# Routing of a top-2 mixture of experts: doubling prefix sums, float32r lists in four chunks, gate weights gathered with the rows

### Which function is being tuned?

```python
h = h_norm * gamma[:, None, :] + beta[:, None, :]
h_flat = h.reshape(-1, D)                                   # 2048 x 256
probs = jax.nn.softmax(h_flat @ router_w, axis=-1)          # 8 experts
gates, idx = jax.lax.top_k(probs, TOPK)                     # 2 of 8
gates = gates / gates.sum(-1, keepdims=True)
combine = jnp.zeros((N, E), h_flat.dtype).at[jnp.arange(N)[:, None], idx].add(gates)
hid = jax.nn.relu(jnp.einsum('nd,edf->nef', h_flat, exp_w1) + exp_b1)   # FF = 1024
eout = jnp.einsum('nef,efd->ned', hid, exp_w2) + exp_b2
y = jnp.einsum('ned,ne->nd', eout, combine)
return x + y.reshape(x.shape)
```

### What was edited?

Routing and the expert stage's gates are written anew. The prefix sum over 16 tiles is made by four adds at distances 1, 2, 4 and 8, and the one over the experts by three, both in buffers padded with zeros. The one-hot matrices become float32r, are written in four chunks, and give the lists of tokens alone. The gates are put into a table of 8 columns for each token, which is stored beside its row in DRAM and gathered with it; in each slot two VectorE steps pick the column of the slot's expert. The stores of the rows and of the output are issued in another order, and so are the first steps of the expert stage.

```diff
-        hs = [sb(f"hs{k}", [P, 2, D])[:] for k in range(2)]
+        hs = [sb(f"hs{k}", [P, 2, D + NE])[:] for k in range(2)]
+        gates = sb("gates", [P, WB, 2])
+        gate_e = sb("gate_e", [P, WB, 2, NE])
-        h_rows = nc.dram_tensor("h_rows", [N, D], F32, kind="Internal").ap()
+        h_rows = nc.dram_tensor("h_rows", [N, D + NE], F32, kind="Internal").ap()
...
-            for q in range(4):
-                sp.wait_ge(row_ev, 2 * q + 2)
-                load(rows_view[:, 4 * q:4 * q + 4, :], HR[q], st_h)
-            load(out[0:N, :].rearrange("(t p) d -> p t d", p=P), XR, st_y)
+            out_view = out[0:N, :].rearrange("(t p) d -> p t d", p=P)
+            for b in range(B):
+                sp.wait_ge(EV["n3"], 2 * b + 2)
+                load(out_view[:, QT * b:QT * (b + 1), :], XR[:, QT * b:QT * (b + 1), :], st_y)
+                for q in range(2 * b, 2 * b + 2):
+                    sp.wait_ge(row_ev, 2 * q + 2)
+                    load(rows_view[:, 4 * q:4 * q + 4, 0:D], HR[q], st_h)
+            sp.wait_ge(w8_done, 1)
+            load(rows_view[:, :, D:D + NE], w8, st_h)
...
                     pool.wait_ge(hst_mm, n + 3)
+                    pool.wait_ge(hst_ev, n + 3)
                     pool.sem_inc(turn["pool"], 1)
                     gather(k % 2)
...
             for k in range(2):
-                pe.wait_ge(pick_done, k + 1)
                 for t in range(NT):
-                    last = mm(ps[:, 2, 0:2 * NHALF], lane[:, k, t, :], pick[:, k, t, :, :].rearrange("p w s -> p (w s)"),
-                              start=k + t == 0, stop=k == 1 and t == NT - 1)
+                    if t % (NT // 2) == 0:
+                        pe.wait_ge(pick_done, 2 * k + t // (NT // 2) + 1)
+                    last = mm(ps[:, 2, 0:NHALF], lane[:, k, t, :], pick[:, k, t, :], start=k + t == 0,
+                              stop=k == 1 and t == NT - 1)
             last.then_inc(list_mm, 1)
...
             rows_in(0, 0)
+            layer1(0, 0)
             rows_in(1, 1)
-            layer1(0, 0)
...
-            for k in range(2):
-                link(tt(gate[:, k, :], pm[:, :, k], row16b, ALU.mult))
+            link(tt(gate, pm[:, :, 0:2].rearrange("p t k -> p k t"),
+                    row16b.rearrange("p (o t) -> p o t", o=1).to_broadcast((P, 2, NT)), ALU.mult))
...
-            for k in range(2):
-                link(tt(oh[k], experts, pif[:, :, k:k + 1].to_broadcast((P, NT, NE)), ALU.is_equal))
-            tt(oh[2], oh[0], oh[1], ALU.add).then_inc(oh_done, 1)
+            link(tt(oh[:, 0:2, :, :], cst(C_IOTA, NE).rearrange("p (a o e) -> p a o e", a=1, o=1).to_broadcast((P, 2, NT, NE)),
+                    pif.rearrange("p t (k o) -> p k t o", o=1).to_broadcast((P, 2, NT, NE)), ALU.is_equal))
+            tt(oh[:, 2, :, :], oh[:, 0, :, :], oh[:, 1, :, :], ALU.add).then_inc(oh_done, 1)
+
+            link(tt(prod, oh[:, 0:2, :, :], gate.rearrange("p k (t o) -> p k t o", o=1).to_broadcast((P, 2, NT, NE)), ALU.mult))
+            tt(w8, prod[:, 0, :, :], prod[:, 1, :, :], ALU.add).then_inc(w8_done, 1)
...
-            for t in range(NT):
-                link(tt(cum[:, t + 1, :], cum[:, t, :], tot[:, t, :], ALU.add))
...
+            for n in range(4):
+                src, dst = run[n % 2], run[1 - n % 2]
+                link(tt(dst[:, pad:, :], src[:, pad:, :], src[:, pad - 2 ** n:pad - 2 ** n + NT, :], ALU.add))
...
-            for e in range(NE):
-                link(tt(base[:, 2, e:e + 1], base[:, 1, e:e + 1], base[:, 0, e:e + 1], ALU.add))
-                if e < NE - 1:
-                    link(cp(base[:, 1, e + 1:e + 2], base[:, 2, e:e + 1]))
+            for n in range(3):
+                src, dst = ends[n % 2], ends[1 - n % 2]
+                link(tt(dst[:, low:], src[:, low:], src[:, low - 2 ** n:low - 2 ** n + NE], ALU.add))
...
-            for k in range(2):
-                link(tt(prod, pos, oh[k], ALU.mult))
-                link(v.tensor_reduce(place[:, k, :], prod, AX.X, ALU.add))
+            link(tt(prod, pos.rearrange("p (o t) e -> p o t e", o=1).to_broadcast((P, 2, NT, NE)), oh[:, 0:2, :, :], ALU.mult))
+            link(v.tensor_reduce(place, prod, AX.X, ALU.add))
...
-            link(v.memset(se, 0.0))
-            for e in range(NE):
-                link(stt(se, cst(C_S128, NHALF), base[:, 2, e:e + 1], se, ALU.is_ge, ALU.add))
+            link(tt(past, cst(C_S128, NHALF).rearrange("p (s o) -> p s o", o=1).to_broadcast((P, NHALF, NE)),
+                    end.rearrange("p (o e) -> p o e", o=1).to_broadcast((P, NHALF, NE)), ALU.is_ge))
+            link(v.tensor_reduce(se, past, AX.X, ALU.add))
...
             for k in range(2):
-                link(tt(pick[:, k, :, 0, :], starts, over(slot[:, k, :], NHALF), ALU.is_equal))
-                tt(lane[:, k, :, :], lanes, over(place[:, k, :], P), ALU.is_equal)
-                tt(pick[:, k, :, 1, :], pick[:, k, :, 0, :], over(gate[:, k, :], NHALF), ALU.mult)
-                link(v.engine_nop())
-                tt(pick[:, k, :, 0, :], pick[:, k, :, 0, :], over(cst(C_TOK, NT), NHALF), ALU.mult).then_inc(pick_done, 1)
+                for t in (slice(0, NT // 2), slice(NT // 2, NT)):
+                    link(tt(pick[:, k, t, :], starts, over(slot[:, k, t], NHALF), ALU.is_equal))
+                    tt(lane[:, k, t, :], lanes, over(place[:, k, t], P), ALU.is_equal)
+                    tt(pick[:, k, t, :], pick[:, k, t, :], over(cst(C_TOK + t.start, NT // 2), NHALF), ALU.mult).then_inc(pick_done, 1)
...
-            lower1(0, 0)
             v.wait_ge(list_mm, 1)
-            link(cp(lists, ps[:, 2, 0:2 * NHALF]))
-
-            link(ts(idx_g, lists[:, 0:NHALF], -1.0, 0.0, ALU.add, ALU.max))
+            listed = ps[:, 2, 0:NHALF]
+            link(ts(idx_g, listed, -1.0, 0.0, ALU.add, ALU.max))
...
+                tt(gate_e[:, k % WB, :, :], hs[k % 2][:, :, D:D + NE],
+                   chosen[:, bass.ds(2 * n, 1), :].to_broadcast((P, 2, NE)), ALU.mult).then_inc(gate_mul, 1)
                 rows = ps[:, k % 2, :].rearrange("p (c t) -> p c t", c=DC)
                 cp(hsTh[k % 2], rows).then_inc(hst_hi, 1)
+                v.wait_ge(gate_mul, n + 1)
+                v.tensor_reduce(gates[:, k % WB, :], gate_e[:, k % WB, :, :], AX.X, ALU.add).then_inc(gate_done, 1)
                 v.wait_ge(hst_hi, n + 1)
                 tt(hsTl[k % 2], rows, hsTh[k % 2], ALU.subtract).then_inc(hst_ev, 1)
...
-            for n in range(4):
-                gather_idx(n, n, n >= 2)
+            for n in range(2):
+                gather_idx(n, n, False)
+            link(tt(chosen, cst(C_IOTA, NE).rearrange("p (o e) -> p o e", o=1).to_broadcast((P, NHALF, NE)),
+                    se.rearrange("p (s o) -> p s o", o=1).to_broadcast((P, NHALF, NE)), ALU.is_equal))
+            lower1(0, 0)
+            gather_idx(2, 2, True)
             rows_out(0, 0)
-            rows_out(1, 1)
+            gather_idx(3, 3, True)
             lower1(1, 1)
             lower2(0, 0)
+            rows_out(1, 1)
             lower_e(0, 0)
```

More of the change, by code:

```diff
@@ L140, in build @@
             V = early("V", [P, NT, VROW])
+            with nc.sbuf_tensor("lane", [P, 2, NT, P], F32R) as lane:
+                pass
             MN = early("MN", [P, QT, S], BF16)
+            with nc.sbuf_tensor("pick", [P, 2, NT, NHALF], F32R) as pick:
+                pass
             with nc.sbuf_tensor("QF", [P, 16384], F32R) as QF:
@@ L235, in build @@
         pif = carve(arena_qk, NT * 2).rearrange("p (t k) -> p t k", k=2)
-        oh = [carve(arena_qk, NT * NE).rearrange("p (t e) -> p t e", e=NE) for _ in range(3)]
-        tot = carve(arena_qk, NT * NE).rearrange("p (t e) -> p t e", e=NE)
-        cum = carve(arena_qk, (NT + 1) * NE).rearrange("p (t e) -> p t e", e=NE)
+        oh = carve(arena_qk, 3 * NT * NE).rearrange("p (k t e) -> p k t e", k=3, e=NE)
         pos = carve(arena_qk, NT * NE).rearrange("p (t e) -> p t e", e=NE)
-        prod = carve(arena_qk, NT * NE).rearrange("p (t e) -> p t e", e=NE)
         row16 = carve(arena_qk, NT)
@@ L245, in build @@
         slot = carve(arena_qk, 2 * NT).rearrange("p (k t) -> p k t", k=2)
-        base = carve(arena_qk, 3 * NE).rearrange("p (k e) -> p k e", k=3)
+        rounded = carve(arena_qk, NE)
+        ends = [carve(arena_qk, NE // 2 + NE) for _ in range(2)]
         assert at[0] <= 8192
-        lane = MN[:, :, :].rearrange("p t k -> p (t k)").bitcast(F32).rearrange("p (k t l) -> p k t l", k=2, t=NT)
-        pick = arena_qk[:, 0:2 * NT * 2 * NHALF].rearrange("p (k t w s) -> p k t w s", k=2, t=NT, w=2)
-        lists = ctxT[:, 0, 1024:1024 + 2 * NHALF]
+        at[0] = 3072
+        run = [carve(arena_qk, (NT // 2 + NT) * NE).rearrange("p (t e) -> p t e", e=NE) for _ in range(2)]
+        prod = carve(arena_qk, 2 * NT * NE).rearrange("p (k t e) -> p k t e", k=2, e=NE)
+        past = carve(arena_qk, NHALF * NE).rearrange("p (s e) -> p s e", e=NE)
```

(112 more changed lines are left out.)

### What did one profiled run look like?

How to read it: one execution, slowest core, us unless ns; L and a number is a source line. 1 busy time by engine, 2 the same in 40 slices (tenths; PEclk the granted TensorE clock), 3 DMA queues, 4 the chain that set the end, 5 groups by cost and what they waited for, 6 DMA issues and landing times.

```text
span 1218.2 us, 27787 instructions
## 1 busy us (share of the span) xinstructions
PE 1088.3 (89%) x10267; PEld 864.0 (71%) x10392; DVE 710.3 (58%) x1345; ACT 774.5 (64%) x1433; POOL 618.7 (51%) x470
## 2 busy tenths in 40 slices
PE   3888999999999999989997998797546999999995
PEld 3545777777776777767776476385446999999995
DVE  6645655666565566556664015427575778787872
ACT  3436888888887888868883413413215787877872
POOL 3837777779988777667770000000004454545533
PEclk9989999999999999989999998897557999999998
DMA  8498877899878888877860000001254878778852
GB/s 265 136 409 286 249 250 249 266 324 323 267 262 302 304 277 254 285 255 250 250 191 1 1 1 1 0 1 35 92 201 131 240 207 248 222 231 232 226 144 26
DMA packets 105154, 240.43 MB, mean 197 GB/s; under 512 B 12768, under 2 KB 53728, under 8 KB 105056
## 3 DMA queue, kind: packets, MB, share of 16 engines
q1 hardware_dynamic: 93952, 222.50, 55.5%
q0 software_dynamic: 11104, 16.52, 6.7%
HBM read 218.02 MB, written 18.87 MB: 194 GB/s over the span
## 4 chain that ended last, share of the span: by engine, by line
PE 81%; DVE 7%; DMA 3%; issue 3%; POOL 3%; ACT 2%; SPq 0%; POOLq 0%; DVEq 0%; ACTq 0%
PE ps L951 21%; PE ps L763 20%; PE ps L707 10%; PE ps L696 7%; PE ps L874 5%; PE ps L862 4%; PE ps L689 4%; PE ps L670 2%; POOL arena_b L522 1%; PE ps L839 1%; PE ps L931 1%; PE ps L821 1%; DVE tail L1393 1%; DMA k_parts<-arena_b 1%; DVE arena_pt L1404 1%
## 5 line engine op out<-in xcount | busy, mean ns | idle before, releaser
L1352 DVE CUSTOM_DVE_ANT_0 arena_b<-ps,arena_b 128x1024 f32<-128x1024 f32 x256 | 304.0, 1222 | 161.5 <-PE ps L696 142.7
L1104 ACT ACTIVATE arena_pt<-ps 128x512 f32<-128x512 f32 x512 | 291.1, 594 | 97.7 <-PE ps L763 97.6
L763 PE MATMUL ps<-consts,arena_b 128*128 128x128 f32 x2048 | 285.5, 281 | 1.1 <-ACT arena_pt L1104 0.7
L522 POOL TENSOR_TENSOR arena_b<-arena_b,MN 128x1024 f32<-128x1024 f32 x128 | 274.2, 2142 | 15.5 <-DMA arena_b<-in_fside 13.4
L763 PEld LDWEIGHTS ps<-consts,arena_b 128*128 128x128 f32 x2048 | 219.5, 142 | 84.3 <-issue 73.5
L529 POOL TENSOR_SCALAR arena_b<-arena_b,rowmax 128x1024 f32<-128x1024 f32 x128 | 143.6, 1122 | 122.9 <-DVE rowmax L1352 122.4
L1088 ACT ACTIVATE arena_b<-arena_b,rowmax 128x512 f32<-128x512 f32 x256 | 183.4, 717 | 10.6 <-DVE rowmax L1352 10.6
L594 POOL DMA_INDIRECT out_rows<-ysb,ctxT x46 | 88.3, 1919 | 128.4 <-DVE ysb L1612 118.5
L707 PE MATMUL ps<-arena_pt,V 128*32 128x128 f32 x4096 | 139.0, 277 | 0.0
L707 PEld LDWEIGHTS ps<-arena_pt,V 128*32 128x32 f32 x4096 | 104.6, 110 | 46.2 <-issue 46.0
L579 POOL DMA_DIRECT2D out_rows<-arena_qk x1 | 0.8, 794 | 235.9 <-ACT arena_pt L1148 235.9
(11 more groups left out here) (235 smaller groups left out, 1752.0 us busy)
## 6 DMA issues: line engine op xcount, KB each, us to landing
arena_b<-in_fside SPq DMA_DIRECT2D x256, 512.0 KB, 4.7
arena_b<-in_e_w SPq DMA_DIRECT2D x46, 1024.0 KB, 5.6
q_parts<-arena_b SPq DMA_DIRECT2D x8, 512.0 KB, 6.7
k_parts<-arena_b SPq DMA_DIRECT2D x8, 512.0 KB, 8.8
QF<-q_parts SPq DMA_DIRECT2D x8, 512.0 KB, 7.1
QF<-k_parts SPq DMA_DIRECT2D x8, 512.0 KB, 10.6
QF<-q_parts SPq DMA_DIRECT2D x16, 256.0 KB, 5.3
QF<-k_parts SPq DMA_DIRECT2D x16, 256.0 KB, 5.4
```

Of the source, the lines that this page charges most:

```text
L522: tt(SC[:, j, :], SC[:, j, :], m.rearrange("p a k -> p (a k)"), ALU.add).then_inc(masked, 1)
L763: last = pe.transpose(ps[:, 4 + half, t * P:(t + 1) * P], SC[:, j, half * BLK + t * P:half * BLK + (t + 1) * P], ident)
L1104: go(PT[:, e, r, half * BLK:(half + 1) * BLK], ps[:, 4 + half, :], ACT.Exp, scale=-1.0).then_inc(exp_done, 1)
L1352: v.tensor_tensor_reduce(out=SC[:, j, :], in0=ps[:, 2 * (j % 2):2 * (j % 2) + 2, :].rearrange("p a k -> p (a k)"), in1=SC[:, j, :], scale= ...
```

### How fast was the old version?

| what | before |
|---|---|
| time, median of 3 | 1218.26 us (1217.88 to 1218.88) |
| profiled execution, its own time | 1220.01 us |
| its span | 1218.2 us |
| mean granted TensorE clock | 0.944 of full speed |
| PE busy | 1088.3 us (89%) |
| DVE busy | 710.3 us (58%) |
| ACT busy | 774.5 us (64%) |
| POOL busy | 618.7 us (51%) |
| moved by DMA | 240.43 MB |

### What was expected?

The expert stage was taken as TensorE-bound (12.00 of 12.00 us busy), so savings before it count one for one: 6.6 + 9.2 + 0.3 (a dropped copy) + 1.1 = 17.2; 1218.3 - 17.2 = 1201.1 us, range 1197.5 to 1205.0.

### Faster or slower?

Change in run time: -1.0%.

The changed kernel takes 1206.35 us, median of 4 runs (1204.62 to 1206.56), against 1218.57 us (1217.88 to 1219.93) of the kernel before, measured beside it. The ratio is 0.9895, 95% interval 0.9878 to 0.9912, so it is about 12 us faster. The forecast was 17.2 us faster.

The account below looks back on a forecast made before the run.

Parts of the forecast that it names:

- the start of the experts: Layer 1 of slot 0 no longer waits for slot 1's rows, but two gate steps come in: saves 1.1 us.
- the lists: List matmuls between router and experts, in four quarters of 2.1 us, ready after 9.9 instead of 19.1: saves 9.2 us.
- VectorE's small steps: Chain between router and lists: scan steps save 4.5 us, owner steps 1.4, merged pairs about 0.7; together 6.6.
- The last quarter on TensorE: Last eight list matmuls: at most an eighth of 13.98 us, likely 1.2 since float32r and half as wide.
- the expert stage keeps its pace: Per slot VectorE is busy 9.43 of 12.00 us; two gate steps with their waits add some 0.5, which fits.
- The loss of 1 us a slot: Gate steps before layer 1 cost each of 23 slots 1 us, giving 1224 us; slower was given 0.02.
- the low half of the weights ... fits the wait for the gather: At the experts' start, slot 0's weight subtraction on VectorE fits the gather wait, within the 1.1 us saving.
- should still land in time: Weight loads start about 7 us earlier, their consumers 17 us earlier; the loads should still arrive in time.

### Why the prediction missed

The kernel became about 12 us faster because the serial chain between router and experts became shorter: from the router's first matmul to layer 1 of slot 0, the routing, 59.60 us became 46.97. Of 17.2 us forecast, 3.7 were lost in one step, the start of the experts, and 0.8 in the lists.

- That VectorE's small steps lie on the path one for one, and save 6.6 us: right. From the router's first matmul to the first one-hot 29.88 us became 23.28. With the two prefix sums alone put back into serial form, the way to layer 1 grew by 4.14 us; 15 scan steps take 2.98 us where four wide ones take 1.27. The median of that kernel, 1207.07 us, is only 0.7 us above the changed kernel's. In its profiled execution the router began 1.54 us earlier and 96 of the expert matmuls took 11.77 us at full clock in place of 13.14; the edit touches neither.
- That the lists come 9.2 us sooner: right in kind, 8.38 measured. VectorE sets the pace with 8.7 us for four quarters, as forecast. The last quarter on TensorE was put at 1.2 us "since they are float32r and half as wide", with an eighth of 13.98 us (1.75) as the most, and took 1.90. The half width gave nothing: in float32, 64 passes took 13.98 us with 92 columns and 13.89 with 46. With float32 put back alone the kernel took 1211.14 us and the lists came 5.51 us later, so the chunks without the type brought only 2.9 of the 8.38.
- That the expert stage keeps its pace with the gate steps in it: right, TensorE is busy 12.00 of 12.00 us as before, and from layer 1 of slot 0 to the end 294.7 us became 293.9. The loss of 1 us a slot that was named as the strongest way to a slower kernel did not come.
- That layer 1 of slot 0 need no longer wait for slot 1's rows: right as far as the trace goes, from landed rows to layer 1 4.25 us became 2.79; the order was not undone alone.
- **That "the low half of the weights ... fits the wait for the gather": this is the step that failed.** The term for the start of the experts, a gain of 1.1 us, came out as a loss of 2.6. The 2.29 us subtraction does fit VectorE's idle time, but two others pay for it. GpSimd's first issue of the gather ran beside it and took 3.12 us instead of 1.07; and the subtraction's end lets slot 2's weight load of 1 MB go at 902.13, which moves at the same time as the gather, whose rows then land 3.86 us after the second issue instead of 1.86. Together 4.06 us from the copy of the indices to the landed rows. With the subtraction put back before the lists, the issue took 1.07 us again; with that load held until the rows had landed, they landed 1.77 us after the issue; with both, the gather took 5.03 us as in the kernel before (5.02), the routing was 3.99 us shorter, and the kernel took 1200.62 us (1197.51 to 1204.05).
- That weight loads "should still land in time": right for those who use the weights, and the wrong question. They could also be in the way of others.

The first price could have been read before the change. The trace of the kernel before has the same subtraction, for slot 1, beside a later issue of a gather, and that issue takes 2.68 us:

```profile
924.69 2.28 DVE L1562 TENSOR_TENSOR EW1l<-arena_b,EW1h 128x2048 fp32r<-128x2048 f32 x1
...
925.11 2.68 POOL L588 DMA_INDIRECT hs<-h_rows,ctxT  x1 [0.30 <-issue]
```

So 17.2 less 3.7 less 0.8 leaves 12.7 us, where the routing shows 12.63 and the medians 12.2.

For the first half of the loss, the page SBUF — State Buffer of the Trainium skill, section "SBUF: two separate sides", states a rule: VectorE and GpSimd hold a pair of SBUF ports one at a time, for a whole instruction, also where VectorE has two SBUF inputs and GpSimd reads SBUF. The trace agrees with that rule: the subtraction reads two tiles and the issue reads the index tile, and the issue ends at 902.84, 0.94 us after the subtraction's end at 901.90. That the ports are the reason no run here isolates; the runs show that the subtraction is. For the second half, the page DMA: Bandwidth & Descriptors of the Trainium skill, section "Queues, rings and completion order", says that each DMA engine takes turns between its queues packet by packet. The lateness of 2.0 us fits that; that the turns are the mechanism no run here isolates, only that the load is the cause.

The rows of 1056 bytes are not the cause: with rows of 1024 bytes, the gates left out, the gather still took 8.63 us of the 9.08. With both edits the wide rows landed 1.86 us after the second issue, as narrow ones had before the change. Nor are the first four weight loads the cause: they stood untouched while the delay in landing went away, and with the lists in float32 the DMA engines moved nothing from 901 until slot 2's load left at 905.61, and yet the gather took 8.87 us.

What stays open: all stretches are read from one execution of each kernel; the order of layer 1 before slot 1's rows was not undone alone; and why the attention and dense blocks, the same in all the kernels, end up to 4.8 us apart (860.18 to 864.98) was not looked into.

### What carries over to other kernels?

An instruction moved into an engine's idle time is not free if an instruction of another engine is held up beside it (2.05 us here) or if its semaphore lets a transfer go (2.00 us here): for each moved step, list who runs beside it in its new place and what its end releases. The gather that everything waits for should have the DMA engines to itself, and a prefetch can wait for it when its data is not needed soon: slot 2's weights were first read at 923.09, 21 us after their load left. And on a chain of small dependent steps count steps, not elements: 16 steps over 8 elements cost 0.20 us each and four over 128 elements 0.32.

### What was not expected of the hardware?

- A GpSimd-issued gather beside a VectorE subtraction of two SBUF tiles is held until 0.82 to 0.94 us after that ends, a little less than an unhindered issue takes (0.94 to 1.07 us). Which of the issues is held turned on 0.1 us: a subtraction 0.11 us ahead of the first issue held that one (3.12 us), one 0.01 us ahead of it held the second (1.79 us). Slot 2's gather shows it again, with 2.30 and 1.89 us beside the next two subtractions.
- With 46 or 92 columns a float32 list matmul pass took 0.217 or 0.218 us at a granted clock of 0.50, which is 1.2 GHz. It is not the columns that set it there.
- In one of the eight traces (serial sums) TensorE's clock did not fall behind slot 0's first layer: 11.77 us at 1.00 instead of 13.14 to 13.28 at 0.87 to 0.88, for the same 96 matmuls. Of a comparison of 1 us between two single executions, this alone can be more than all.
